# Spreading the weight preparation of a transformer layer over its later stages

### What does this kernel compute?

```python
# D=2048, H=16 heads of 128, hidden 5632, S=4096
def quantize(w):
    gamma = mean(abs(w))
    return clip(round(w / (gamma + 1e-8)), -1, 1)

def attn(x):                     # attends over the 16 heads of one position
    q = (x @ wq.T).reshape(b, s, H, 128) * 128 ** -0.5
    k = (x @ wk.T).reshape(b, s, H, 128)
    v = (x @ wv.T).reshape(b, s, H, 128)
    p = softmax(einsum('bshd,bstd->bsht', q, k))
    out = einsum('bsht,bstd->bshd', p, v)
    return out.transpose(0, 2, 1, 3).reshape(b, s, H * 128) @ wo.T

def ffn(x):
    h = sigmoid(x @ quantize(w1).T) * (x @ quantize(w2).T)
    return h @ quantize(w3).T

x = x + layernorm(attn(layernorm(x)))
x = x + layernorm(ffn(layernorm(x)))
```

### Which lines change?

The barriers go. The first stage keeps only the casts and the transposes of wq, wk, wv and wo, each gated by its own cast. The mean absolute values of w1, w2 and w3 are taken in tiles of up to 2048 columns, up to 17 tiles after each chunk's projections. Quantising stands in the output stage, in tiles of up to 1024 columns, 9 behind each block of 128 rows, and up to 3 DMA transposes of quantised weights follow there through one slab; what is left of either is finished before the feed-forward. Loads for both go through GpSimd's queue. The attention groups are worked in pairs, the mask is added by a matmul in PSUM, the maximum is subtracted on VectorE, and one exponential covers four blocks whose sums VectorE takes. The feed-forward streams w1 and w2 through two buffers in place of four.

```diff
-    cast_toks = [dma("gpsimd", [],
-                     lambda e, a=wbf[w], b=win["w" + w]: e.dma_start(a, b))
-                 for w in ("q", "k", "v", "o")]
...
+    cast_tok = {w: dma("gpsimd", [],
+                       lambda e, a=wbf[w], b=win["w" + w]: e.dma_start(a, b))
+                for w in ("q", "k", "v", "o")}
...
             ttok = dma("sync",
-                       cast_toks + ([tr_cons[b]] if tr_cons[b] else []),
-                       lambda e, d=tslab[b], s=wbf[w], Dc=Dc: e.dma_start(
+                       [cast_tok[w]] + ([tr_cons[b]] if tr_cons[b] else []),
+                       lambda e, d=tslab_A[b], s=wbf[w], Dc=Dc: e.dma_start(
...
+    def emit_gamma_step():
+        if g_state["i"] >= len(g_tiles):
+            return False
+        wi, srcw, t, c0, cw = g_tiles[g_state["i"]]
+        b = g_state["i"] % 2
+        g_state["i"] += 1
+        tok = dma("gpsimd", [(V, g_state["cons"][b])],
+                  lambda e, d=wload_g[b], s=srcw, t=t, c0=c0, cw=cw:
+                  e.dma_start(d[:, 0:cw],
+                              s[t * 128:(t + 1) * 128, c0:c0 + cw]))
...
+            ve([tok], lambda e, s=wload_g[b], cw=cw, a=acol: e.tensor_reduce(
+                gtmp[:, a + 3:a + 4], s[:, 0:cw], AX.X, ALU.add,
+                apply_absolute_value=True), V)
+            ve([], lambda e, a=acol: e.tensor_tensor(
+                gtmp[:, a:a + 1], gtmp[:, a:a + 1], gtmp[:, a + 3:a + 4],
+                ALU.add), V)
+        g_state["cons"][b] = V.n
+        return True
...
                 bank_free[bank] = [(ECTR[ename], ECTR[ename].n)]
+        for _ in range(17):
+            if not emit_gamma_step():
+                break
         ln1T_cons[par] = T.n
         qkv_done = [(V, V.n), (C, C.n)]
...
+        for it in range(8):
+            halves = []
+            for hv in range(2):
...
+                te(tw, lambda e, b=sbk: e.matmul(
+                    ps[b][:], ident, mask4bf, start=True, stop=False), None)
...
+                ve([(T, sc_mm)], lambda e, b=sbk, d=nm: e.tensor_reduce(
+                    d, ps[b][:].rearrange("p (g cc) -> p g cc", g=4), AX.X,
+                    ALU.max, negate=True), V)
...
+                se([(V, sub_done), (T, last_aT_mm[hv])],
+                   lambda e, s=sm, d=ex: e.activation(d, s, ACT.Exp), C)
...
+                ve([(C, last_exp[hv])], lambda e, s=ex, d=su: e.tensor_reduce(
+                    d, s.rearrange("p (g cc) -> p g cc", g=4), AX.X,
+                    ALU.add), V)
...
+    def emit_quant_step():
...
+        tok = dma("gpsimd", snapQ + [(V, q_state["cons"][b])],
+                  lambda e, d=wload_q[b], s=srcw, t=t, c0=c0, cw=cw:
+                  e.dma_start(d[:, 0:cw],
+                              s[t * 128:(t + 1) * 128, c0:c0 + cw]))
+        ve([tok, (V, thr_done)] +
+           ([q_state["st"][b]] if q_state["st"][b] else []),
+           lambda e, s=wload_q[b], cw=cw, wi=wi: e.tensor_scalar(
+               lbuf[:, 0:cw], s[:, 0:cw], thrn[:, wi:wi + 1], None,
+               ALU.is_le), V)
+        ve([], lambda e, s=wload_q[b], q=qstage[b], cw=cw, wi=wi:
+           e.scalar_tensor_tensor(q[:, 0:cw], s[:, 0:cw],
+                                  thr[:, wi:wi + 1], lbuf[:, 0:cw],
+                                  ALU.is_ge, ALU.subtract), V)
+        q_state["cons"][b] = V.n
+        stok = dma("scalar", [(V, V.n)],
+                   lambda e, q=qstage[b], d=dstw, t=t, c0=c0, cw=cw:
+                   e.dma_start(d[t * 128:(t + 1) * 128, c0:c0 + cw],
+                               q[:, 0:cw]))
...
+    def emit_transpose_step():
...
+        if q_state["i"] < w_tile_count[wi]:
+            return False
+        t_state["i"] += 1
+        gate = latest(q_state["store_toks"][wi])
+        prev = [t_state["cons"]] if t_state["cons"] else []
+        if kind == "12":
+            ttok = dma("sync", gate + prev,
...
+            stok = dma("scalar", [ttok],
...
+        t_state["cons"] = stok
...
-        xg_ld = dma("gpsimd", [(V, xg_cons[par])],
+        xg_ld = dma("sync", snapO + [(V, xg_cons[par])],
...
+        for _ in range(9):
+            if not emit_quant_step():
+                break
+        for _ in range(3):
+            if not emit_transpose_step():
+                break
+
+    while emit_quant_step():
+        pass
+    while emit_transpose_step():
+        pass
...
-            rb1 = (2 * cp) % 4
-            rb2 = (2 * cp + 1) % 4
-            w1_ld = dma("sync", [(T, w12_cons[rb1])],
+            rb1 = 0
+            rb2 = 1
+            w1_ld = dma("sync", [(T, w12_cons[rb1])] + w1T_gate,
...
-            w2_ld = dma("sync", [(T, w12_cons[rb2])],
+            w2_ld = dma("sync", [(T, w12_cons[rb2])] + w2T_gate,
```

More of the change, by code:

```diff
@@ L118, in build_nc @@
     gtmp = FA[:, 640:768]
+    mask4bf = FA[:, 13568:13824].bitcast(BF16)
     bf0, f0 = 640, 768
@@ L304, in build_nc @@
[L304 to L361, removed]
@@ L362, in build_nc @@
-    q_gate = {wi: latest(q_store_toks[wi]) for wi in range(3)}
+    tslab_A = [BF[:, 51840 + i * 5632: 51840 + (i + 1) * 5632]
+               for i in range(2)]
+    cast_tok = {w: dma("gpsimd", [],
+                       lambda e, a=wbf[w], b=win["w" + w]: e.dma_start(a, b))
+                for w in ("q", "k", "v", "o")}
+    wT_gate = {}
     tr_cons = [None, None]
     ti = 0
+    attn_store_toks = []
     for w in ("q", "k", "v", "o"):
+        toks = []
         for Dc in range(16):
@@ L385, in build_nc @@
                         s[:, 0:2048].rearrange("p (h c) -> p h c", h=16)))
[L387 to L419, removed]
+            tr_cons[b] = stok
+            toks.append(stok)
+            attn_store_toks.append(stok)
+        wT_gate[w] = latest(toks)
+    woT_gate = wT_gate["o"]
+    wload_g = [FA[:, 7936 + i * 2048: 7936 + (i + 1) * 2048] for i in range(2)]
+    g_state = {"i": 0, "cons": [0, 0], "first": {0: True, 1: True, 2: True}}
+    g_tiles = []
+    for wi, (srcw, nt, wdt) in enumerate(((w1_h, 44, 2048), (w2_h, 44, 2048),
+                                          (w3_h, 16, 5632))):
+        for t in range(nt):
+            for c0 in range(0, wdt, 2048):
+                cw = min(2048, wdt - c0)
+                g_tiles.append((wi, srcw, t, c0, cw))
@@ new lines, in emit_gamma_step @@
+    def emit_gamma_step():
[8 more added lines that the diff above has]
+                              s[t * 128:(t + 1) * 128, c0:c0 + cw]))
+        acol = 70 + wi
+        if g_state["first"][wi]:
+            g_state["first"][wi] = False
+            ve([tok], lambda e, s=wload_g[b], cw=cw, a=acol: e.tensor_reduce(
+                gtmp[:, a:a + 1], s[:, 0:cw], AX.X, ALU.add,
+                apply_absolute_value=True), V)
+        else:
+            ve([tok], lambda e, s=wload_g[b], cw=cw, a=acol: e.tensor_reduce(
+                gtmp[:, a + 3:a + 4], s[:, 0:cw], AX.X, ALU.add,
+                apply_absolute_value=True), V)
+            ve([], lambda e, a=acol: e.tensor_tensor(
[3 more added lines that the diff above has]
+        return True
@@ L451, in build_nc @@
     wst_cons = [0, 0, 0]
-    A_cons = [None, None]
+    A_cons = [latest(attn_store_toks), latest(attn_store_toks)]
+    A_store_tok = []
     bank_free = {i: None for i in range(8)}
@@ L642, in build_nc @@
-        A_cons[c % 2] = dma(
+        for it in range(8):
+            halves = []
+            for hv in range(2):
+                g4 = 2 * it + hv
+                sbk = 4 if hv == 0 else 7
+                tw = [(V, vgrp_done)] + (bank_free[sbk] or []) + consts_toks
+                te(tw, lambda e, b=sbk: e.matmul(
+                    ps[b][:], ident, mask4bf, start=True, stop=False), None)
+                for i in range(4):
+                    g8 = 4 * g4 + i
+                    te([], lambda e, b=sbk, i=i, g8=g8: e.matmul(
+                        ps[b][:, i * 128:(i + 1) * 128],
+                        QT[:, g8 * 128:(g8 + 1) * 128],
+                        KT[:, g8 * 128:(g8 + 1) * 128],
+                        start=False, stop=(i == 3)),
+                       T if i == 3 else None)
+                sc_mm = T.n
+                nm = nmx4[hv]
+                ve([(T, sc_mm)], lambda e, b=sbk, d=nm: e.tensor_reduce(
+                    d, ps[b][:].rearrange("p (g cc) -> p g cc", g=4), AX.X,
+                    ALU.max, negate=True), V)
+                sm = smask[hv]
+                ve([(C, last_exp[hv])],
+                   lambda e, b=sbk, s=sm, n=nm: e.tensor_tensor(
+                       s.rearrange("p (g cc) -> p g cc", g=4),
+                       ps[b][:].rearrange("p (g cc) -> p g cc", g=4),
+                       n.broadcast_to([128, 4, 128]), ALU.add), V)
+                bank_free[sbk] = [(V, V.n)]
+                sub_done = V.n
+                ex = expS[hv]
+                se([(V, sub_done), (T, last_aT_mm[hv])],
+                   lambda e, s=sm, d=ex: e.activation(d, s, ACT.Exp), C)
+                last_exp[hv] = C.n
+                su = sums4[hv]
```

(204 more changed lines are left out.)

122 lines of the change are left out of this document (14 added, 108 removed).

### Where does the old version spend its time?

The page is one execution under the profiler, slowest core; times in us unless marked ns, Lnnn a source line. Parts: engine busy times, 40 slices in busy tenths (PEclk is TensorE's granted clock), DMA queues, the critical chain, the costliest instruction groups (busy, mean ns, idle before and its releaser), DMA issues.

```text
span 10209.0 us, 78341 instructions; the slowest of 8 cores (10012.5 to 10209.0 us)
## 1 busy us (share of the span) xinstructions
PE 5917.3 (58%) x27140; PEld 2682.8 (26%) x27140; DVE 2475.1 (24%) x2883; ACT 1378.2 (14%) x2865; POOL 38.0 (0%) x72
## 2 busy tenths in 40 slices
PE   0000000000745844674475769898989898989897
PEld 0000000000322322332232324343434343434343
DVE  0456660000133123222324651111111111111111
ACT  0000000000131232223223430000000000000000
POOL 0000000000000000000000000000000000000000
PEclk9999999999866766886687989999999999999998
DMA  9887799996423332333224554444444444444443
GB/s 124 221 287 270 268 316 181 222 224 175 137 82 99 110 95 86 131 110 93 85 95 140 168 160 152 150 160 150 161 155 159 158 158 157 157 157 156 157 158 133
DMA packets 1171701, 1622.53 MB, mean 159 GB/s; under 512 B 923248, under 2 KB 945904, under 8 KB 1112944
## 3 DMA queue, kind: packets, MB, share of 16 engines
q1 hardware_dynamic: 752752, 1227.40, 38.5%
q10 hardware_dynamic: 404160, 289.43, 9.4%
q0 software_dynamic: 14400, 100.68, 5.2%
HBM read 1225.16 MB, written 322.96 MB: 152 GB/s over the span
## 4 chain that ended last, share of the span: by engine, by line
PE 50%; DMA 23%; DVE 13%; ACT 6%; issue 3%; another core or an unknown queue 3%; ACTq 1%; SPq 1%; DVEq 0%
PE ps L513 14%; PE ps L792 11%; PE ps L801 11%; PE ps L839 11%; DMA q<-bfar 4%; DMA f32ar<-w 3%; DMA bfar<-q 3%; DMA bfar<-w3T 3%; ACT bfar L590 3%; ACT f32ar L261 2%; DVE f32ar L313 2%; DVE bfar L352 2%; DMA out<-f32ar 1%; DMA w3T<-bfar 1%
## 5 line engine op out<-in xcount | busy, mean ns | idle before, releaser
L513 PE MATMUL ps<-bfar 128*128 128x512 bf16 x6144 | 1430.4, 399 | 1812.1 <-DMA bfar<-wT_q 1811.9
L792 PE MATMUL ps<-bfar 128*128 128x512 bf16 x5632 | 1291.2, 383 | 221.2 <-ACT f32ar L810 170.4
L839 PE MATMUL ps<-bfar 128*128 128x512 bf16 x5632 | 1274.9, 390 | 160.8 <-DMA bfar<-w3T 152.4
L513 PEld LDWEIGHTS ps<-bfar 128*128 128x128 bf16 x6144 | 624.2, 102 | 2615.4 <-issue 2119.2
L801 PE MATMUL ps<-bfar 128*128 128x512 bf16 x5632 | 1273.0, 379 | 0.0
L792 PEld LDWEIGHTS ps<-bfar 128*128 128x128 bf16 x5632 | 554.8, 99 | 901.5 <-issue 249.2
L839 PEld LDWEIGHTS ps<-bfar 128*128 128x128 bf16 x5632 | 559.9, 100 | 875.8 <-issue 252.6
L813 DVE TENSOR_TENSOR bfar<-ps,f32ar 128x512 bf16<-128x512 f32 x352 | 243.5, 692 | 2167.6 <-PE ps L801 2099.7
L801 PEld LDWEIGHTS ps<-bfar 128*128 128x128 bf16 x5632 | 551.1, 98 | 664.5
L607 PE MATMUL ps<-bfar 128*128 128x128 bf16 x512 | 74.9, 301 | 929.3 <-DVE bfar L599 929.3
L695 PE MATMUL ps<-bfar 128*128 128x512 bf16 x2048 | 487.7, 403 | 159.2 <-ACT f32ar L705 107.0
(11 more groups left out here) (68 smaller groups left out, 2317.3 us busy)
## 6 DMA issues: line engine op xcount, KB each, us to landing
f32ar<-w SPq DMA_DIRECT2D x176, 1024.0 KB, 6.5
bfar<-w1T SPq DMA_DIRECT2D x352, 512.0 KB, 3.5
bfar<-w2T SPq DMA_DIRECT2D x352, 512.0 KB, 3.5
bfar<-w3T SPq DMA_DIRECT2D x64, 2816.0 KB, 11.4
f32ar<-w SPq DMA_DIRECT2D x32, 2816.0 KB, 13.7
bfar<-wT_q SPq DMA_DIRECT2D x128, 512.0 KB, 3.5
bfar<-wT_k SPq DMA_DIRECT2D x128, 512.0 KB, 3.3
bfar<-wT_v SPq DMA_DIRECT2D x128, 512.0 KB, 3.3
```

What stands on the lines that cost most here:

```text
L513: e.matmul(ps[b][:], wl[:, Dc * 128:(Dc + 1) * 128], lt[:, Dc * 512:(Dc + 1) * 512], start=(Dc == 0), stop=(Dc == 15)),
L792: lambda e, b=b1, w=w12s[rb1], Dc=Dc: e.matmul(ps[b][:], w[:, Dc * 128:(Dc + 1) * 128], ln3T[:, Dc * 512:(Dc + 1) * 512], start=(Dc == 0), ...
L839: e.matmul(ps[b][:], hid[:, cc * 512 + posb * 128: cc * 512 + (posb + 1) * 128], w3h[half][:, ccl * 512:(ccl + 1) * 512], start=(cc == 0), ...
```

### What were the times without the change?

| what | value |
| --- | --- |
| time, median of 3 runs | 10154.99 us (lowest 10151.43) |
| the profiled execution: its time, span of the slowest core | 10210.6 us, 10209.0 us |
| busy: PE, DVE, ACT | 5917.3 us (58%), 2475.1 us (24%), 1378.2 us (14%) |
| the span's first 2545 us: PE busy | 0.74 us |
| last transpose of weights to the first projection, 2545 to 2619 us | PE busy 0.00 us |
| projections and attention, 2619 to 5413 us | PE busy 1703.23 us, granted clock 0.72 |
| output projection, 5413 to 6084 us | PE busy 487.75 us, granted clock 0.88 |
| feed-forward, 6084 to 10209 us | PE busy 3725.54 us, granted clock 0.95 |

### What happened to the run time?

New time over old: 1.0626, so slower.

The change made the kernel slower: 11017.42 us against 10184.24 us, medians of 10 runs each; the ratio is 1.0626, 95% interval 1.0582 to 1.0671. In some executions the cores of one die show a lower granted clock and the time is some per cent longer; the ratio leaves these out, and the medians do not. The profiled execution of the changed kernel took 10835.19 us.

The account below looks back on a forecast made before the run. TensorE idles until about 2619 us; removed work returns where VectorE works in program order. 10155 − 2100 + 800 − 360 + 2100 + 180 gives about 10,775 us; predicted 10,750, between 9,850 and 11,700, slower by over 2% at 0.58.

Parts of the forecast that it names:

- 4.5 us per tile: Output stage: each of 272 small quantising tiles with two buffers takes 4.5 us, half the landing plus the work.
- The front: Before the first projection: four casts, their transposes and one layernorm stay, projections start near 500 us, 2,100 us removed.
- The averages: Between a chunk's projections and its attention: 17 tiles cost 100 us per chunk, 800 us added in all.
- The attention gain: Attention: grouped exponentials and two interleaved halves take 45 us out of a 341 us chunk, 360 us in all.
- The output stage: Output stage of 671 us: quantising and the transposes of the weights together add 2,100 us.
- quantising: Output stage: 272 small tiles with two buffers add 1,200 us, at least the 456 us of VectorE work.
- the slabs: Output stage: with one slab, 500 us for the 32 wide transposes and 400 for the third matrix, mostly exposed before feed-forward.
- The feed-forward: Feed-forward: one buffer per weight, with wake-up delays, costs 0.5 us for each of 352 pairs, 180 us added.
- the growth of projections and attention: Projections with averages and attention: 800 us added less 360 us gained, +440 us.

### Why was the prediction right?

**The main cause.** The forecast, 10775 us from 10155, is a ratio of 1.061, and 1.0626 was measured. The quantising and the transposes of w1, w2 and w3 took 713 + 419 + 246 = 1378 us in front. Moved into the output stage they lengthened it from 695 to 2689 us, by 1994 us: none of it was hidden, and it became 616 us dearer. The rest of the front gave back 482 us, and the longer projections and feed-forward took 504 us, so the net loss of 638 us is about this 616.

Test kernels show that the price is the form. They load untransposed blocks where the changed kernel transposes by DMA, which left the output stage at 2665 us. With all of the moved work in one stretch ahead of the output loop, in the same small tiles, the stage was 2609 us: the mixing hid nothing. With the old large tiles and two slabs at that place it was 2069 us; of this gain of 540 us, 335 are the quantising and 207 the second slab. With the work mixed in as before and only the buffers of the small tiles doubled, the stage was 2298 us, while VectorE's waits for their loads and stores fell from 536 to 111 us at the same 936 us of work. Two small buffers on an engine that works in program order left a 5 us load exposed for every two tiles. This is how the prediction had argued, with 4.5 us per tile; the chain gives about 40 us for nine. What the size of the tiles and the other queue do, apart from the depth, was not taken apart.

**The front was overrated.** The prediction removed 2100 us and let the projections start near 500 us, after one cast; they started at 729 us, so 1860 us went. The step that failed is that the transposes would start after the first cast, beside the later ones. SyncE issued the first transpose at 83 us, but it shared the DMA engines with the casts, and its issue took 227.8 us. From the row of that tensor's instructions on the slowest core (duration ns min/median/max, first and last start):

```profile
L313 SPq DMA_TRANSPOSE bfar<-wbf_q x16: 1425/2714/227835, 83.1 to 405.3; - x16
```

The queues of the same core up to 320 us (packets, MB, share of the 16 engines): the casts' queue q0 held nearly all of the time.

```profile
q0 software_dynamic: 1256, 34.78, 96.1%
q1 hardware_dynamic: 4120, 1.46, 3.6%
```

The first transposed slab was stored at 317 us, just after the last cast had landed. Gating each weight by its own cast therefore bought next to nothing. The Trainium skill, "DMA: Bandwidth & Descriptors", section "Queues, rings and completion order", says that a DMA engine takes turns between queues packet by packet. In these rows what the profile counts as a packet held 27.7 KB on average for the casts and 0.35 KB for the other queue. With parts so unequal, taking turns gives no even split of time or bytes; the turns themselves the rows do not show.

**The averages were overrated too, in size only.** The prediction put them at 800 us, from a 1 MB load by GpSimd that landed after 14.6 us; that row was of loads of x, in the output stage, with rows far apart. The weight tiles landed after 5.4 us. That the spacing of the rows made the difference is not shown: loads of rows in order by the same queue took 12.3 us in the feed-forward before. The wait that the averages cause, TensorE held at the transposes of V by VectorE's reductions, was 579.3 us in eight chunks on core 3. The attention gain is then about 322 us (579 less the stage's growth of 257), with 360 forecast. The pace agrees: a pair of groups starts every 12.0 us where it was 16.9, 314 us over 64 pairs.

**The output stage was right to about 5%.** 2100 us were forecast and 1994 us came: nine tiles per block near 40 us, a block with three transposes 107 us in place of 58.5, and the transposes of w3 alone from 6052 to about 6350 us, with TensorE idle. Its parts hold too. With the moved work in one stretch, quantising took 1076 us (1200 forecast), and the slabs 876 us (500 + 400 forecast). What the prediction did not say is that SyncE's order exposes these last 300 us. On the slowest core the last store of w2's slabs was issued at 5706 us, and the feed-forward first loaded w3 at 6705 us, but its first load of w1 stood behind the transposes of w3 in SyncE's list and was issued at 6373 us. Another order was not tried.

**The feed-forward was right in kind and underrated.** With one buffer for each weight, the prediction took 0.5 us for each of 352 pairs of products, 180 us, because a 3.5 us load has to hide behind 3.67 us of matmuls. The stage grew by 247 us on core 3, and giving the weights four buffers again took 290 us away (4355 to 4065 us, 0.82 us a pair). Of these 290 us, 163 are waits for w1 and w2 after the first, 34 are waits for w3, and 88 are longer matmul spans in the profile at the same granted clock, which the prediction had not in its sum.

The mechanism of the main loss was right. That the total came so close was luck in part. The saving in front was forecast 240 us too large and the feed-forward's growth 67 us too small; the growth of projections and attention was forecast 183 us too large, that of the output stage 106 us too large. These nearly cancel. With both losses undone, the old form at the new place and four weight buffers, the kernel took 9932.55 us in its fastest execution, against 10118.54 us for the kernel before: the direction hung on the form of the moved work and on two buffers, not on moving it.

### What carries over to other kernels?

Work moved from an idle front to a busy stage is not hidden by the move alone: here 1378 us came back as 1994. On an engine that works in program order, a ring needs enough buffers to cover a landing; half the depth at the same place cost 367 us. When a move needs space, count what the shrunken rings lose: a load that just fitted behind one consumer's work (3.5 us behind 3.67 us) was already too long for a ring of one. Price a load by a row of the same source in a like stage, not by one of the same size and queue: 1 MB by one queue took 5.4 to 14.6 us here.

### What had not been expected of the hardware

- A transfer issued beside large casts from HBM to HBM hardly moved until they were done: 227.8 us for the issue of one transpose whose median was 2.7 us. A plain load at the same place showed the same, 231.4 us, so it is not peculiar to transposes.
- A 512 KB tile by GpSimd's queue landed after 5.3 us in the output stage, a 1 MB tile after 5.4 us beside the projections. In the same stage a tile of half the size, 256 KB, took 3.7 us: halving tiles to save space lowers the rate at which a fixed number of buffers is filled.
- TensorE's matmul spans in the profile shrank by 88 us (3805 to 3717 us, same count, same granted clock of 0.96) when its weights stopped arriving late: here the late loads cost more than the waits booked to them.
